# A transformer layer on eight cores: output halves in one run each, and every second weight chunk loaded by SP

## The chip, the cores and the metric

The kernel runs on the 8 cores of one Trainium2 chip. Each core computes one batch element of 4096 tokens on its own; nothing is exchanged between cores. The metric is the device time in microseconds of the slowest core.

## What is computed

One layer over x of shape (8, 4096, 1024), float32: attention and a feed-forward net (FFN), each with a layer norm before and after it. The FFN's weights are quantised to -1, 0 and 1 inside the kernel. Cut from the reference:

```python
def _quantize(W):
    gamma = jnp.mean(jnp.abs(W))
    return jnp.clip(jnp.round(W / (gamma + EPS)), -1.0, 1.0)

def _L0_ffn_ref(x, W1, b1, W2, b2):
    h = jax.nn.relu(jnp.einsum('bsd,fd->bsf', x, _quantize(W1)) + b1)   # 1024 -> 4096
    return jnp.einsum('bsf,df->bsd', h, _quantize(W2)) + b2             # 4096 -> 1024

# _L0_attn_ref: q, k, v = x @ W.T + b in 16 heads of 64; causal softmax; out @ Wo.T + bo
x = x + _layernorm(_L0_attn_ref(_layernorm(x), Wq, bq, Wk, bk, Wv, bv, Wo, bo))
x = x + _layernorm(_L0_ffn_ref(_layernorm(x), W1, b1, W2, b2))
```

## The kernel before

The program is written as one list of operations (`Sched.add`), each with its engine, what it reads and what it writes. Each engine executes its own operations in the order in which they were added, and waits on semaphores for the operations of other engines on which one depends. Dependencies go by keys, such as ("pSC",) for a whole accumulation buffer. The order of the work on an engine is therefore the order of the Python code. `Sched.barrier` puts a no-op on every engine that waits for everything before.

There are three stages, with a barrier between them.

1. Attention. It works through 8 groups of 512 tokens, twice (8 heads each time), and writes its result to a DRAM tensor OTS, split over tiles of 128 tokens. The sums of |W1| and |W2| are formed beside it.
2. Quantising. W1 and W2 are loaded in 32 chunks of 1 MB (128 partitions x 2048 float32), `quant_chunk`, lines 658 to 682. Chunk idx goes into the staging buffer s_wst[idx % 2]. The load is issued on POOL ("gp"). ScalarE then makes |w| times the scale (L670) and the sign (L674), both out of s_wst, and DVE makes the mask (L677) and the product (L680), which is the quantised weight in s_w1qT or s_w2qT. A buffer may be loaded again when L674 has read it. The load of Wo, s_woT, stands ahead of these loads on POOL.
3. Output projection and FFN, 16 windows of 2 tiles of 128 tokens. For window w the code is, in this order (lines 870 to 886; before the first window there is no previous one, and after the last one stage2a and both stage2b follow without the rest):

```python
stage1a(2 * w); stage1a(2 * w + 1)     # Wo
stage2a(prevw)                         # FFN, first layer, previous window
stage1ln(2 * w); stage1ln(2 * w + 1)   # layer norms
stage2b(prevw, 0)                      # FFN, second layer, even tile
stage1b(2 * w); stage1b(2 * w + 1)     # transposes
stage2b(prevw, 1)                      # FFN, second layer, odd tile
```

- stage1a (L765, L773): attention output times Wo, into pBA for the even tile and pBB for the odd one. These have 1024 columns, so two halves of 512 columns. A first matmul per half puts in the bias bo: its stationary operand is a row of ones with one partition, its result the bias on every row. Then come 8 matmuls per half over the contraction, c = 0 to 7.
- stage1ln: the chain `ln_chain` (L718 bn_stats of each half, L722, then L724 and L727 on ScalarE, L730 on DVE, L737 twice on ScalarE), the addition of x (L786), and a second ln_chain. It is work of DVE and ScalarE alone.
- stage1b: TensorE transposes the result in 8 blocks into pSA and pSB (L802); ScalarE copies them to s_ln3T (L810).
- stage2a: for each of 32 blocks of the hidden layer 8 matmuls of 256 columns, into pSA and pSB in turn (L822), and a relu on ScalarE (L828) into s_hT.
- stage2b: for one tile a bias matmul into pSC and one into pSD (L841), then 32 steps of the contraction, fc = 0 to 31, each with a matmul for the half in pSC and one for the half in pSD (L851). They depend on all 32 relus of stage2a. Then an ln_chain on pSC and pSD, the addition of s_x1 (L861), and the store of y, issued on SP.

In stage 2 SP issues nothing; in stage 3 it issues the loads of s_otr (L750) and the stores of y.

Of the kernel before, what the change touches and what calls it, by code (L numbers as in the profile page):

```python
# [16 lines left out]
DC = 8  # L17
FC = 32
# [116 lines left out]
def build_program(T=4096, debug=False):  # L135
# [3 lines left out]
    S = Sched()  # L139
# [28 lines left out]
    with st:  # L168
# [6 lines left out]
        pSC = st.enter_context(nc.psum_tensor("pSC", [128, 512], F32))  # L175
        pSD = st.enter_context(nc.psum_tensor("pSD", [128, 512], F32))
# [18 lines left out]
        def dma(eng, out_ap, in_ap, key, reads=(), writes=()):  # L195
            S.add(eng, lambda e, o=out_ap, i=in_ap: e.dma_start(o, i),
                  reads=reads, writes=writes, dma=key)
# [460 lines left out]
        def quant_chunk(idx, dr, rc, hh, col, dst):  # L658
            b = idx % 2
            wkey = ("w1q",) if col == 0 else ("w2q",)  # L660
            if hh is None:
                src = dr.rearrange("(c p) d -> p c d", p=128)[
                    :, 2 * rc:2 * rc + 2, :]
                s_in = s_wst[b][:].rearrange("p (c d) -> p c d", c=2)
            else:
                src = dr[rc * 128:(rc + 1) * 128, hh * 2048:(hh + 1) * 2048]
                s_in = s_wst[b][:]
            S.add("gp", lambda e, src=src, s_in=s_in: e.dma_start(s_in, src),
                  writes=[("wst", b)], dma="wst%d" % b)
            S.add("ac", lambda e, b=b, col=col: e.activation(  # L670
                s_abs[b][:], s_wst[b][:], AF.Abs,
                scale=s_gs[:, col:col + 1]),
                reads=[("wst", b), ("gs",)], writes=[("abs", b)])
            S.add("ac", lambda e, b=b: e.activation(  # L674
                s_sg[b][:], s_wst[b][:], AF.Sign),
                reads=[("wst", b)], writes=[("sg", b)])
            S.add("dv", lambda e, b=b: e.tensor_scalar(  # L677
                s_msk[b][:], s_abs[b][:], 0.5, None, ALU.is_gt),
                reads=[("abs", b)], writes=[("msk", b)])
            S.add("dv", lambda e, b=b, dst=dst: e.tensor_mul(  # L680
                dst, s_msk[b][:], s_sg[b][:]),
                reads=[("msk", b), ("sg", b)], writes=wkey)

        qi = 0
        for rc in range(8):
            for hh in range(2):
                dst = s_w1qT[:, rc * FF + hh * 2048: rc * FF + (hh + 1) * 2048]
                quant_chunk(qi, d_w1T, rc, hh, 0, dst)
                qi += 1
        for rc in range(16):  # L690
            dst = s_w2qT[:, 2 * rc * D: 2 * (rc + 1) * D]
            quant_chunk(qi, d_w2T, rc, None, 1, dst)
            qi += 1
# [21 lines left out]
        def ln_chain(b, srcs, out_ap, out_keys, out_srcs=None):  # L715
            rd = []
            for half, (ap, keys) in enumerate(srcs):
                S.add("dv", lambda e, b=b, ap=ap, half=half: e.bn_stats(  # L718
                    s_st12d[b][:, half * 6:half * 6 + 6], ap),
                    reads=list(keys), writes=[("dst12", b, half)])  # L720
                rd += list(keys)
            S.add("dv", lambda e, b=b: e.bn_aggr(s_st2d[b][:], s_st12d[b][:]),  # L722
                  reads=[("dst12", b, 0), ("dst12", b, 1)], writes=[("dst2", b)])
            S.add("ac", lambda e, b=b: e.activation(  # L724
                s_rstdd[b][:], s_st2d[b][:, 1:2], AF.Ln, bias=s_eps[:]),
                reads=[("dst2", b), ("eps",)], writes=[("drstd", b)])
            S.add("ac", lambda e, b=b: e.activation(  # L727
                s_rstdd[b][:], s_rstdd[b][:], AF.Exp, scale=-0.5),
                reads=[("drstd", b)], writes=[("drstd", b)])
            S.add("dv", lambda e, b=b: e.tensor_scalar(  # L730
                s_st2d[b][:, 0:1], s_st2d[b][:, 0:1], s_rstdd[b][:], -1.0,
                ALU.mult, ALU.mult),
                reads=[("dst2", b), ("drstd", b)], writes=[("dst2", b)])
            nsrc = out_srcs if out_srcs is not None else srcs
            for half, (ap, keys) in enumerate(nsrc):
                S.add("ac", lambda e, b=b, ap=ap, half=half, out_ap=out_ap:
                      e.activation(  # L737
                    out_ap[:, half * 512:(half + 1) * 512], ap, AF.Identity,
                    bias=s_st2d[b][:, 0:1], scale=s_rstdd[b][:]),
                    reads=list(keys) + [("dst2", b), ("drstd", b)],  # L740
                    writes=list(out_keys))
# [5 lines left out]
        def otr_load(t):  # L747
            if t >= NT:
                return
            S.add("sp", lambda e, t=t: e.dma_start(  # L750
                s_otr[t % 4][:].rearrange("p (a s) -> p a s", a=8),
                d_ots[:, t, :, :]),
                reads=[("OTS", pair, t // 4) for pair in range(8)],
                writes=[("otr", t % 4)], dma="otr%d" % (t % 4))

        def stage1a(t):
            tl = t % 2
            x4 = t % 4
            pA = pBA if tl == 0 else pBB
            pAk = "pBA" if tl == 0 else "pBB"  # L760
            otr_load(t + 2)
            dma("gp", s_xb2[tl][:], d_x[t * 128:(t + 1) * 128, :], "xb2%d" % tl,
                writes=[("xb2", tl)])
            for half in range(2):
                S.add("te", lambda e, pA=pA, half=half: e.matmul(  # L765
                    pA[:, half * 512:(half + 1) * 512], s_ones_r[:],
                    s_bo[0:1, half * 512:(half + 1) * 512],
                    start=True, stop=False),
                    reads=[("bo",), ("ones",)], writes=[(pAk,)])
            for c in range(DC):  # L770
                for half in range(2):
                    S.add("te", lambda e, pA=pA, half=half, c=c, x4=x4:
                          e.matmul(  # L773
                        pA[:, half * 512:(half + 1) * 512],
                        s_otr[x4][:, c * 128:(c + 1) * 128],
                        s_woT[:, c * D + half * 512: c * D + (half + 1) * 512],
                        start=False, stop=(c == DC - 1)),
                        reads=[("otr", x4), ("wo",)], writes=[(pAk,)])
# [56 lines left out]
        def stage2b(w, tl):  # L835
            t = 2 * w + tl
            x4 = t % 4
            for half in range(2):
                pO = pSC if half == 0 else pSD
                pOk = "pSC" if half == 0 else "pSD"  # L840
                S.add("te", lambda e, pO=pO, half=half: e.matmul(  # L841
                    pO[:, 0:512], s_ones_r[:],
                    s_b2[0:1, half * 512:(half + 1) * 512],
                    start=True, stop=False),
                    reads=[("b2",), ("ones",)], writes=[(pOk,)])
            for fc in range(FC):
                for half in range(2):
                    pO = pSC if half == 0 else pSD
                    pOk = "pSC" if half == 0 else "pSD"
                    S.add("te", lambda e, pO=pO, half=half, fc=fc, tl=tl:  # L850
                          e.matmul(  # L851
                        pO[:, 0:512],
                        s_hT[:, fc * 256 + tl * 128: fc * 256 + tl * 128 + 128],
                        s_w2qT[:, fc * D + half * 512:
                               fc * D + (half + 1) * 512],
                        start=False, stop=(fc == FC - 1)),
                        reads=hkeys + w2keys, writes=[(pOk,)])
            ln_chain(2 + tl,
                     [(pSC[:, 0:512], [("pSC",)]), (pSD[:, 0:512], [("pSD",)])],
                     s_outst[0][:], [("os", 0)])  # L860
            S.add("dv", lambda e, tl=tl, x4=x4: e.tensor_add(  # L861
                s_outst[0][:], s_outst[0][:], s_x1[x4][:]),
                reads=[("os", 0), ("x1", x4)], writes=[("os", 0)])
            dma("sp", d_y[t * 128:(t + 1) * 128, :], s_outst[0][:],
                "yst0", reads=[("os", 0)], writes=[("y", t)])
# [4 lines left out]
        for w in range(NW):  # L870
# [12 lines left out]
            prevw = w  # L883
        stage2a(prevw)
        stage2b(prevw, 0)
        stage2b(prevw, 1)

# [45 lines left out]
```

How the kernel before makes its waits and increments, by code:

```python
            def run(eng):  # L114
                clock = {}
                for op in engops:
                    for sname, val in sorted(op["waits"]):
                        if clock.get(sname, 0) < val:
                            eng.wait_ge(sems[sname], val)
                            clock[sname] = val
                    inst = op["fn"](eng)
                    if op["dma"] is not None:
                        inst.then_inc(sems["D" + str(op["dma"])], 16)
                    elif op["needed"]:
                        inst.then_inc(sems["E" + op["eng"]], 1)
```

## Time and profile before

| | us |
|---|---|
| time, median of 2 runs | 3428.02 (3426.15 to 3429.9) |
| time of the profiled execution | 3423.39 |
| its span on the slowest core, core 7 | 3421.9 |
| spans of the eight cores | 3403.1 to 3421.9 |
| TensorE (PE) busy | 2664.8 |
| ScalarE (ACT) busy | 1929.1 |
| VectorE (DVE) busy | 956.3 |
| GpSimd (POOL) busy | 125.4 |

The profiled execution's own time is 1.5 us over the span of its slowest core. Busy times are sums over the whole span; the three stages have different limits, so they are to be read by stage. The mean granted TensorE clock of the cores is 0.886 to 0.894 of full speed. The matmuls are pipelined: one of 512 columns is shown with 0.38 us, and the next one starts before it ends.

### The profile page before, as it was taken

The page shows a single profiled execution, that of the slowest core. Times are in us where ns is not written, and L with a number is a line of the kernel's source. Part 1 is how long each engine was busy: PE and PEld are TensorE (multiplying, and loading weights), DVE is VectorE, ACT ScalarE, POOL GpSimd, SP SyncE. Part 2 cuts the span into 40 slices and gives each one's busy share as a digit, 9 for nine tenths or more (in the row PEclk, how much of TensorE's full clock was granted, in tenths as well). Part 3 has the DMA queues.
Part 4 walks back from the last instruction along what each step waited for, and adds up shares of the span by engine and source line. Part 5 has one row for each costly group of instructions (what it writes and reads, how often), then busy time and mean ns, then how long its engine had stood idle before and what let it go on. Part 6 is the DMA issues. An engine that isn't in the chain of part 4 may idle for free.

```text
span 3421.9 us, 42201 instructions; the slowest of 8 cores (3403.1 to 3421.9 us)
## 1 busy us (share of the span) xinstructions
PE 2664.8 (78%) x14120; PEld 1185.9 (35%) x14120; DVE 956.3 (28%) x1688; ACT 1929.1 (56%) x2711; POOL 125.4 (4%) x205
## 2 busy tenths in 40 slices
PE   2467787787888778889798810499989999999898
PEld 0133222222222333233222200255555555555554
DVE  1565424314121554323210024311221121112211
ACT  2135575676888367777879957444343333444432
POOL 0000000000000000000000001000000000000000
PEclk9878798897999889999999955699999999999999
DMA  5332202202000111000000056300011010000100
GB/s 100 116 102 80 79 13 72 77 5 76 5 28 5 32 55 32 25 12 28 17 4 5 4 149 209 105 32 32 32 38 44 32 44 32 32 32 32 38 25 19
DMA packets 47234, 162.25 MB, mean 47 GB/s; under 512 B 5936, under 2 KB 6064, under 8 KB 44976
## 3 DMA queue, kind: packets, MB, share of 16 engines
q0 software_dynamic: 27872, 100.69, 10.3%
q1 hardware_dynamic: 19152, 58.85, 5.3%
q8 instruction: 120, 1.97, 0.2%
q14 instruction: 90, 0.74, 0.1%
HBM read 142.75 MB, written 25.17 MB: 49 GB/s over the span
## 4 chain that ended last, share of the span: by engine, by line
PE 51%; ACT 22%; issue 10%; DMA 8%; DVE 8%; ACTq 1%; DVEq 0%; POOL 0%; POOLq 0%; PEldq 0%; SPq 0%
ACT s_PT L513 10%; PE pSA L822 7%; PE pSB L822 7%; PE pSA L478 5%; PE pSC L851 4%; PE pSD L851 4%; PE pSB L478 3%; PE pBA L502 3%; PE pBB L502 3%; DMA s_gbuf<-w2T 2%; ACT s_PT L520 2%; PE pBA L773 2%; PE pSD L428 2%; DMA s_gbuf<-w1T 2%; DMA s_wst<-w1T 2%
## 5 line engine op out<-in xcount | busy, mean ns | idle before, releaser
L513 ACT ACTIVATE s_PT<-pBA,s_cneg 128x1024 bf16<-128x1024 f32 x512 | 581.3, 1135 | 262.9 <-PE pBA L502 262.2
L513 ACT ACTIVATE s_PT<-pBB,s_cneg 128x1024 bf16<-128x1024 f32 x448 | 509.0, 1136 | 15.0 <-PE pBB L502 14.7
L502 PE MATMUL pBA<-s_QT,s_KT 64*128 64x512 bf16 x1152 | 244.6, 415 | 247.2 <-ACT s_PT L513 231.0
L478 PE MATMUL pSA<-s_PT,s_V 128*128 128x512 bf16 x960 | 406.8, 424 | 17.1 <-DVE s_PT L530 16.3
L851 PE MATMUL pSC<-s_w2qT,s_hT 128*128 128x512 bf16 x1024 | 407.6, 398 | 2.9 <-ACT s_hT L828 2.9
L851 PE MATMUL pSD<-s_w2qT,s_hT 128*128 128x512 bf16 x1024 | 406.0, 396 | 0.0
L478 PE MATMUL pSB<-s_PT,s_V 128*128 128x512 bf16 x960 | 401.2, 418 | 0.1
L822 PE MATMUL pSA<-s_ln3T,s_w1qT 128*128 128x256 bf16 x2048 | 265.5, 272 | 3.2 <-ACT s_hT L828 3.2
L822 PE MATMUL pSB<-s_ln3T,s_w1qT 128*128 128x256 bf16 x2048 | 265.5, 272 | 0.0
L502 PE MATMUL pBB<-s_QT,s_KT 64*128 64x512 bf16 x1152 | 243.9, 415 | 23.1 <-ACT s_PT L520 5.0
L530 DVE TENSOR_TENSOR s_PT<-s_PT,s_tri 128x256 bf16<-128x256 bf16 x256 | 74.0, 292 | 668.8 <-ACT s_PT L513 561.7
L724 ACT ACTIVATE s_rstdd<-s_st2d,s_eps 128x1 f32<-128x1 f32 x96 | 27.7, 288 | 413.2 <-DVE s_st2d L722 413.0
L502 PEld LDWEIGHTS pBA<-s_QT,s_KT 64*128 64x128 bf16 x1152 | 66.0, 94 | 495.4 <-issue 490.1
L828 ACT ACTIVATE s_hT<-pSA,s_b1T 128x256 bf16<-128x256 f32 x256 | 121.4, 474 | 174.0 <-PE pSA L822 174.0
L822 PEld LDWEIGHTS pSA<-s_ln3T,s_w1qT 128*128 128x128 bf16 x2048 | 183.4, 97 | 48.2 <-issue 3.4
L822 PEld LDWEIGHTS pSB<-s_ln3T,s_w1qT 128*128 128x128 bf16 x2048 | 183.5, 97 | 41.1
L478 PEld LDWEIGHTS pSA<-s_PT,s_V 128*128 128x128 bf16 x960 | 93.2, 97 | 268.2 <-issue 268.2
L828 ACT ACTIVATE s_hT<-pSB,s_b1T 128x256 bf16<-128x256 f32 x256 | 121.4, 474 | 102.7 <-PE pSB L822 102.7
L730 DVE TENSOR_SCALAR s_st2d<-s_st2d,s_rstdd 128x1 f32<-128x1 f32 x96 | 20.5, 214 | 527.1 <-ACT s_rstdd L727 527.1
L502 PEld LDWEIGHTS pBB<-s_QT,s_KT 64*128 64x128 bf16 x1152 | 65.1, 94 | 279.6 <-issue 279.6
L765 PE MATMUL pBA<-s_bo,s_ones_r 1*128 1x512 bf16 x32 | 10.4, 408 | 188.4 <-DVE s_w2qT L680 188.4
L851 PEld LDWEIGHTS pSC<-s_w2qT,s_hT 128*128 128x128 bf16 x1024 | 103.9, 102 | 153.0 <-issue 45.3
(144 smaller groups left out, 3111.0 us busy)
## 6 DMA issues: line engine op xcount, KB each, us to landing
s_xb<-x SPq DMA_DIRECT2D x64, 512.0 KB, 4.0
s_gbuf<-w1T POOLq DMA_DIRECT2D x32, 512.0 KB, 5.5
s_gbuf<-w2T POOLq DMA_DIRECT2D x32, 512.0 KB, 4.9
s_wst<-w1T POOLq DMA_DIRECT2D x16, 1024.0 KB, 5.4
s_wst<-w2T POOLq DMA_DIRECT2D x16, 1024.0 KB, 5.4
s_xb<-x POOLq DMA_DIRECT2D x32, 512.0 KB, 3.9
y<-s_outst SPq DMA_DIRECT2D x32, 512.0 KB, 3.0
OTS<-s_OTst POOLq DMA_DIRECT2D x64, 128.0 KB, 2.4
```

The source lines that it names most:

```text
L428: S.add("te", lambda e, c=c, j=j, gpair=gpair, pp=pp: e.matmul(pp[:, 0:512], s_wkT[:, c * D + gpair * 128: c * D + gpair * 128 + 128], s_l ...
L478: par=par, c=c: e.matmul(pOT[:, 0:512], vsl, s_PT[bb][:, par * 512:(par + 1) * 512], start=(c == 0), stop=(c == nchunks - 1)),
L502: qb=qb: e.matmul(pST[:, par * 512:(par + 1) * 512], s_KT[par * 64: par * 64 + 64, pr * T + c * 128: pr * T + (c + 1) * 128], s_QT[qb][par ...
L513: S.add("ac", lambda e, pST=pST, bb=bb, pg=pg: e.activation(s_PT[bb][:], pST[:], AF.Exp, bias=s_cneg[:, 48 + pg:49 + pg], scale=0.125), re ...
L520: lo=lo: e.activation(s_PT[bb][:, par * 512 + lo:(par + 1) * 512], pST[:, par * 512 + lo:(par + 1) * 512], AF.Exp, bias=s_cneg[:, 48 + pg: ...
L530: S.add("dv", lambda e, sl=sl, t2=t2: e.tensor_mul(sl, sl, t2), reads=[("PT", bb), ("tri",)], writes=[("PT", bb)])
L724: S.add("ac", lambda e, b=b: e.activation(s_rstdd[b][:], s_st2d[b][:, 1:2], AF.Ln, bias=s_eps[:]), reads=[("dst2", b), ("eps",)], writes=[ ...
L730: S.add("dv", lambda e, b=b: e.tensor_scalar(s_st2d[b][:, 0:1], s_st2d[b][:, 0:1], s_rstdd[b][:], -1.0, ALU.mult, ALU.mult), reads=[("dst2 ...
L773: e.matmul(pA[:, half * 512:(half + 1) * 512], s_otr[x4][:, c * 128:(c + 1) * 128], s_woT[:, c * D + half * 512: c * D + (half + 1) * 512] ...
L822: e.matmul(ph[:, 256:512], s_w1qT[:, c * FF + fc * 128: c * FF + (fc + 1) * 128], s_ln3T[:, c * 512 + wpar * 256: c * 512 + wpar * 256 + 256],
L828: S.add("ac", lambda e, ph=ph, fc=fc: e.activation(s_hT[:, fc * 256:(fc + 1) * 256], ph[:, 256:512], AF.Relu, bias=s_b1T[:, fc:fc + 1]), r ...
L851: e.matmul(pO[:, 0:512], s_hT[:, fc * 256 + tl * 128: fc * 256 + tl * 128 + 128], s_w2qT[:, fc * D + half * 512: fc * D + (half + 1) * 512 ...
```

## The change

In stage 2 the loads of odd chunks are issued on SP instead of POOL. In stage1a the contraction loop is moved inside the loop over the halves: bias and 8 matmuls of the first half, then bias and 8 of the second. In stage2b likewise: bias and 32 matmuls into pSC, then bias and 32 into pSD. No operation is added or removed, and the orders of DVE and ScalarE are as before.

```diff
@@ quant_chunk
-            S.add("gp", lambda e, src=src, s_in=s_in: e.dma_start(s_in, src),
+            S.add("gp" if b == 0 else "sp",
+                  lambda e, src=src, s_in=s_in: e.dma_start(s_in, src),
                   writes=[("wst", b)], dma="wst%d" % b)
@@ stage1a
                     s_bo[0:1, half * 512:(half + 1) * 512],
                     start=True, stop=False),
                     reads=[("bo",), ("ones",)], writes=[(pAk,)])
-            for c in range(DC):
-                for half in range(2):
+                for c in range(DC):
                     S.add("te", lambda e, pA=pA, half=half, c=c, x4=x4:
                           e.matmul(
                         pA[:, half * 512:(half + 1) * 512],
@@ stage2b
                     s_b2[0:1, half * 512:(half + 1) * 512],
                     start=True, stop=False),
                     reads=[("b2",), ("ones",)], writes=[(pOk,)])
-            for fc in range(FC):
-                for half in range(2):
-                    pO = pSC if half == 0 else pSD
-                    pOk = "pSC" if half == 0 else "pSD"
+                for fc in range(FC):
                     S.add("te", lambda e, pO=pO, half=half, fc=fc, tl=tl:
                           e.matmul(
                         pO[:, 0:512],
```

TensorE's instructions at the start of stage 3, where the first two tiles are multiplied with Wo (s_bo is the bias, s_otr the attention output; in the changed kernel the bias matmul is on line 766):

```order
-L765 MATMUL pBA<-s_bo,s_ones_r 128x512 x2
-L773 MATMUL pBA<-s_woT,s_otr 128x512 x16
-L765 MATMUL pBB<-s_bo,s_ones_r 128x512 x2
-L773 MATMUL pBB<-s_woT,s_otr 128x512 x16
+L766 MATMUL pBA<-s_bo,s_ones_r 128x512
+L773 MATMUL pBA<-s_woT,s_otr 128x512 x8
+L766 MATMUL pBA<-s_bo,s_ones_r 128x512
+L773 MATMUL pBA<-s_woT,s_otr 128x512 x8
+L766 MATMUL pBB<-s_bo,s_ones_r 128x512
+L773 MATMUL pBB<-s_woT,s_otr 128x512 x8
```

One of each tile's two bias matmuls has moved from the tile's start to its middle. TensorE's instructions of stage2b for an even tile in the changed kernel, between the last matmuls of stage2a and the transposes of stage1b (s_b is the bias b2):

```order
 L822 MATMUL pSB<-s_ln3T,s_w1qT 128x256 x8
 L841 MATMUL pSC<-s_b,s_ones_r 128x512
 L848 MATMUL pSC<-s_w2qT,s_hT 128x512 x32
 L841 MATMUL pSD<-s_b,s_ones_r 128x512
 L848 MATMUL pSD<-s_w2qT,s_hT 128x512 x32
 L802 MATMUL pSA<-s_ident,s_xb_0 128x128 x4
```

Before, both bias matmuls stood first, and 32 pairs of one matmul into pSC and one into pSD followed them; the bias of pSD now stands behind pSC's 32. SP's instructions from the end of stage 1 to the start of stage 3:

```order
 L196 DMA s_xb<-x 128x1024 x64
-L72 NO_OP x2
-L750 DMA s_otr<-OTS 128x1024 x6
+L72 NO_OP
+L669 DMA s_wst<-w1T 128x2048 x8
+L669 DMA s_wst<-w2T 128x2x1024 x8
+L72 NO_OP
+L751 DMA s_otr<-OTS 128x1024 x6
```

The 16 loads of odd chunks stand between SP's two barrier no-ops, where nothing stood before.

## Rows read from the trace of the kernel before

**Rows 1.** Busy time by stage: stretch, length, each engine (instructions), clock, DMA share, GB/s.
```profile
1990.00:2171.00 181.00, 0.00 (x0) 0.00 (x0) 78.46 (x64) 121.41 (x64) 20.64 (x33) 0.50 0.61 197
2171.00:3421.90 1250.90, 1133.24 (x7040) 668.59 (x7040) 238.91 (x448) 471.78 (x960) 16.94 (x32) 0.93 0.10 34
```

**Rows 2.** Timeline of the quantising stage: start, length, engine, line, what [idle before <-releaser].
```profile
2143.65 0.70 POOL L668 DMA_DIRECT2D s_wst<-w2T  x1 [4.85 <-DMA s_wst<-w2T]
2143.70 2.00 ACT L670 ACTIVATE s_abs<-s_wst,s_gs 128x2048 f32<-128x2048 f32 x1 [0.61 <-DMA s_wst<-w2T]
2145.61 1.89 ACT L674 ACTIVATE s_sg<-s_wst 128x2048 bf16<-128x2048 f32 x1
...
2148.07 0.70 POOL L668 DMA_DIRECT2D s_wst<-w2T  x1 [3.71 <-ACT s_sg L674]
2149.30 2.00 ACT L670 ACTIVATE s_abs<-s_wst,s_gs 128x2048 f32<-128x2048 f32 x1 [1.80 <-DMA s_wst<-w2T]
```

**Rows 3.** Timeline around an even tile's stage2b, the end of one window.
```profile
2697.22 0.47 ACT L828 ACTIVATE s_hT<-pSB,s_b1T 128x256 bf16<-128x256 f32 x1 [0.40 <-PE pSB L822]
...
2711.43 0.38 PE L851 MATMUL pSD<-s_w2qT,s_hT 128*128 128x512 bf16 x1
...
2712.71 0.21 DVE L730 TENSOR_SCALAR s_st2d<-s_st2d,s_rstdd 128x1 f32<-128x1 f32 x1 [0.86 <-ACT s_rstdd L727]
...
2713.16 0.70 DVE L718 BATCH_NORM_STATS2 s_st12d<-pSC 128x6 f32<-128x512 f32 x1 [0.24 <-issue]
...
2713.78 0.68 DVE L718 BATCH_NORM_STATS2 s_st12d<-pSD 128x6 f32<-128x512 f32 x1
...
2718.33 1.09 PE L802 MATMUL pSA<-s_ident,s_xb 128*128 128x128 f32 x4 [5.64 <-ACT s_ln3T L810]
```

**Rows 4.** TensorE's waits in stage 3: us in total, times, longest us.
```profile
PE pSA L802 <- ACT s_ln3T L810: 90.1, 16, 7.4
...
PE pSC L841 <- ACT s_outst L737: 3.8, 1, 3.8
PE pSA L822 <- ACT s_hT L828: 3.2, 1, 3.2
PE pSC L851 <- ACT s_hT L828: 2.9, 16, 0.2
...
PE pSD L841 <- ACT s_outst L737: 0.6, 1, 0.6
```

**Rows 5.** Timeline: DVE's last operation of stage2b and SP's store of y.
```profile
2717.80 1.22 DVE L861 TENSOR_TENSOR s_outst<-s_outst,s_x 128x1024 f32<-128x1024 f32 x1 [1.96 <-ACT s_outst L737]
...
2719.11 0.34 SPq L196 DMA_DIRECT2D y<-s_outst  x1
```

**Rows 6.** The page's DMA issues: engine, count, KB each, median us from issue to landing.
```profile
s_xb<-x SPq DMA_DIRECT2D x64, 512.0 KB, 4.0
...
s_wst<-w2T POOLq DMA_DIRECT2D x16, 1024.0 KB, 5.4
```

**Rows 7.** Timeline of TensorE in the attention stage: eight matmuls into one bank.
```profile
437.17 1.89 PE L428 MATMUL pSD<-s_ln1T,s_wkT 128*128 128x512 bf16 x8
```

**Rows 8.** Timeline of TensorE from stage2b's last matmul into stage1a.
```profile
2736.63 0.38 PE L851 MATMUL pSD<-s_w2qT,s_hT 128*128 128x512 bf16 x1
2736.94 0.60 PE L765 MATMUL pBA<-s_bo,s_ones_r 1*128 1x512 bf16 x2
2737.47 3.63 PE L773 MATMUL pBA<-s_woT,s_otr 128*128 128x512 bf16 x16
```

**Rows 9.** TensorE in four stretches at half clock: PE busy (instructions), clock, DMA, GB/s.
```profile
2564.54:2571.37 6.83, 5.69 (x17) 0.50 0.47 149
2639.63:2649.87 10.24, 8.55 (x24) 0.50 0.30 104
...
sum 34.14, PE 26.78; mean PE 6.69
```

**Rows 10.** The same of the stretch after the 3.2 us wait at the end.
```profile
3349.60:3353.01 3.41, 3.21 (x16) 0.50 0.37 154
```

## The prediction

> **What bounds the kernel now.** I read the busy time by stage first [rows 1], because a share over the whole span mixes three stages. The attention stage runs to 1990 us and the change doesn't touch it. From 1990 to 2171 us the weights are quantised: TensorE does nothing, ScalarE is busy 121 of 181 us, and the 16 DMA engines 0.61 of the time. From 2171 us to the end TensorE is busy 1133 of 1251 us. So the transfers are to be read in the second stretch, TensorE's order in the third.
>
> Quantising [rows 2]: a chunk of an even number is issued on POOL at 2143.65, and ScalarE starts on it at 2149.30, 5.65 us later. Two activations (L670 to L674 and the 1.89 of L674) take 3.8 us, and POOL issues into the same buffer 0.56 us after the second ends (2145.61 + 1.89 = 2147.50, issue at 2148.07). One buffer thus comes round in 5.65 + 3.8 + 0.56 = 10.0 us, two chunks per round, 5.0 us a chunk; 32 chunks fill the stage. ScalarE has 7.7 us of work in those 10.0, so the loop of each buffer is the bound, not ScalarE and not POOL's queue: issues of the two buffers stand 4.4 us apart and each costs POOL 0.7.
>
> The third stage [rows 3, 4]: the timeline of one window shows who waits at the end of each window. The last relu of the first FFN layer starts at 2697.22. Only then is ScalarE free for the two chains of layer norms (stage1ln), which run on DVE and ScalarE alone. Meanwhile TensorE does stage2b for the even tile; its last matmul starts at 2711.43. The last DVE operation of stage1ln comes at 2712.71, and bn_stats of stage2b's pSC starts behind it at 2713.16, pSD's at 2713.78. ScalarE's copy of pSA comes behind that whole chain, and TensorE goes on at 2718.33, after 5.64 us of waiting. That is the wait that the list of waits has 16 times, 90.1 us in all [rows 4], and it is by far TensorE's largest in this stage. So each window is a TensorE-bound part (from the transposes through stage2b of the odd tile, Wo and stage2a) and a part bound by DVE and ScalarE.
>
> **The change, part by part.** It has three parts.
>
> 1. Odd chunks are issued on SP. Nothing else is in SP's queue between the two barriers, so nothing is late behind them; the even chunks' loop on POOL stays 10.0 us, and ScalarE takes the chunks in turns. On SP the issue follows its releaser faster: DVE ends at 2717.80 + 1.22 = 2719.02 and SP issues at 2719.11, 0.09 us, against 0.56 on POOL [rows 2, 5]. The odd loop may so lose 0.47 us a round, but it then only waits for ScalarE behind the even chunk: I take 0. If those 0.47 did count in 16 rounds: -7.5 us. How long 1 MB takes when SP issues it no row shows; 512 KB take 4.0 us there, and 1 MB takes 5.4 from POOL [rows 6]. Between 4.0 and twice that, 8.0: the nearest row is POOL's with the same bytes, so 5.4, and the round stays. ScalarE starts 0.25 us after a landing (5.65 - 5.4), so at 8.0 the odd loop would be 0.09 + 8.0 + 0.25 + 3.8 = 12.1 us, 2.1 more in 16 rounds: +34 us.
>
> The Trainium skill says that DMAs of several issuing engines run on the same 16 DMA engines and that issuing from several saves only sequencer time (DMA: Bandwidth & Descriptors, "Issuing engines are not separate DMA queues"). That agrees with my 0. The same page gives a first byte after 0.6 us from SP and 1 us from POOL; were that 0.4 us to count in each of the 16 rounds, an estimate by this page would be -6.4 us.
>
> 2. Wo (L773): per tile, the bias matmul and 8 matmuls of one half, then the same for the other half. Both halves are under one key, pBA or pBB, so bn_stats waits for the last matmul as before: no gain. The number of matmuls and of weight loads is unchanged. What changes is how often TensorE goes from a bias matmul (one row of weights) to a full one and back. The steady step of 512 columns is 0.216 us, also with eight in a row into one bank: (1.89 - 0.38)/7 [rows 7]. Into the bias: 2736.94 - 2736.63 = 0.31, 0.09 over the step. Out of it: 2737.47 - 2736.94 = 0.53 for two, 0.10 over [rows 8]. An inserted bias costs 0.19 us beyond its own 0.216. Before there was one such place per tile, now there are two: +0.19 us a tile, +0.38 a window, on TensorE's bound part.
>
> 3. Second FFN layer (L851): 1 + 32 matmuls into pSC, then 1 + 32 into pSD, instead of alternating. Again one bias is inserted: +0.19 a tile. For the even tile a further 0.22 comes: now the pSD bias fits into the 0.18 us wait for the last relu, afterwards it stands behind pSC's 32. In return pSC is complete 33 steps earlier, 7.1 us, and its bn_stats (0.62 between the two starts) could run early. For the even tile DVE isn't there: it comes to bn_stats at 2713.16, behind stage1ln, when both banks were done anyway (2711.43 + 0.38 = 2711.81) [rows 3]. So no gain; nor a loss, because the 0.41 us of delay ends pSD at 2712.2, inside 5.64 us of waiting and before DVE wants it. For the odd tile the layer norm is behind Wo's 8 us, so its earlier end is worth nothing either, and the 0.19 is on TensorE's path.
>
> Sum per window: 2 x 0.19 (Wo) + 0.19 (odd tile) = 0.57 us; 15 windows from the second on: +8.6. The first pair of Wo tiles is waited for by DVE: +0.2. At the end nothing overlaps [rows 4]: three chains (before the last stage2a's relu, 3.2 us waited; between the last two stage2b, 3.8; at the very end) become shorter by one bn_stats, 3 x 0.62 = -1.9. Between the last two stage2b, pSC's matmuls no longer wait for pSD's copy (0.6), and one switch comes in: -0.4. The last even tile pays its 0.41 in the open. End: -1.9. Total 8.6 + 0.2 - 1.9 = +6.9 us.
>
> The clock adds a width. In every window it is at half (0.50, 1.2 GHz) after the wait, until TensorE has been busy again for 5.7 to 8.6 us, mean 6.7 [rows 9]; half of that is lost. Waits shrink from 5.64 to 5.2 us, and the wait of only 3.2 us near the end was followed by half clock too [rows 4, 10], so I expect it in all windows still. But its length varies, and a shifted window can fall on short or long ones: 15 x (5.7 - 6.7)/2 = -7.5 to 15 x (8.6 - 6.7)/2 = +14. I take no shift and keep both ends.
>
> The profiled execution took 3423.4 us, 1.5 over its span: 3430.3. The median shown is 4.6 above it, 3428.0; the comparison will be with such a median, so 3434.9.
>
> **Rivals.**
> - The earlier bn_stats pays in every tile (that is what pSC's 7 us of head start offers): 32 x 0.62 = -20, with the 48 switches (+9) -11, time 3417. The chain rows speak against it, DVE arrives late [rows 3]. Chance 0.12.
> - The clock no longer falls after the shorter wait: 15 x 6.7/2 = -50, time 3385 with the forecast's +6.9. Against it: half clock after 3.2 us. Chance 0.03.
> - The change does nothing measurable, for the bias switch is an effect of that one place (the last product before it, or a new bank), not of the row count: 3428.0 - 1.9 = 3426. For it: only transitions that also change the bank are seen; against it, pSC to pSD changes the bank at 0.216 too. Chance 0.15.
> - Slower by a transfer: 1 MB issued on SP takes 8.0 us rather than 5.4; place s_wst of odd chunks, +34, time 3469. It decides from 5.9 us on, where the odd loop (0.09 + x + 0.25 + 3.8) passes 10.0. For it: two of SP's 512 KB transfers; against: latency is part of each. Chance 0.10.
> - Slower by more: 33 matmuls in a row into one bank could run slower than 8 do. 68 us (2%) would need 33 ns in each of 2048. Against it, the 8 in a row [rows 7]. Chance 0.02.
>
> On the switch the Trainium skill has a rule that speaks against the change: going to another tiling mode drains TensorE (TensorEngine Tiling (Array Packing), "Key Properties"). Whether one row of weights counts as another mode it doesn't say; the rows show 0.10 us a switch. If every switch cost a full drain, an estimate from the matmul's 0.38 against its step of 0.216 is 0.16, so 0.33 an insertion, +15 in the windows instead of +8.6: 3441.
>
> **How the numbers follow.** Forecast (+6.9 by the bias switches) 0.58, the rivals 0.12, 0.03, 0.15, 0.10, 0.02. The range takes the clock's width and the transfer's lower end: 3434.9 - 7.5 (clock) - 7.5 (issue on SP) is 3420, and above 3434.9 + 14 (clock) is 3449, to which I add 3 for a slightly slower transfer: 3452. About 2% (68 us) is what can be told from no change; only the clock case comes near below and only the bank case above, with a tail of the transfer: faster 0.02, same 0.94, slower 0.04.
>
> **What would show it.** Right: in the timeline a gap of 0.31 before each bias matmul (L766, L841) and 0.31 behind, twice a tile; DVE's bn_stats on pSC of the even tile still just ahead of pSD's; the waits for ScalarE's s_ln3T at 5.2 us, some 84 in total; half clock 15 times; chunks of s_wst still every 10.0 us a pair. Wrong: bn_stats of pSC long before pSD's in the even tile with TensorE resuming earlier; steps over 0.22 us inside the 32; a landing time over 5.9 us on SP; a stage from 1990 to 2171 that is longer or shorter by more than 8 us.

## The result and the profile after

The changed kernel takes 3405.4 us (median of 11 runs) against 3425.3 us for the kernel before on the same chips (10 runs). The ratio of the two, over undisturbed runs alone (in the others a die ran at a lower clock), is 0.994, interval 0.993 to 0.995: faster by 0.6%, 20 us. That is clear of the scatter, though under the 2% that the prediction took as what can be told from no change. The prediction was 3434.9 us in a range from 3420 to 3452; the kernel went the other way and lies 15 us below the range.

Which stage gained is read first. The means over the eight cores, from the last matmul of the attention stage to the first of stage 3 and from there to the end: quantising 186.3 us before and 185.6 after; stage 3 1251.3 before and 1233.9 after. The attention stage, which is the same code, differs between cores of one execution by 16 us, so a span of one core says little; the stage does. Busy time by stage of the changed kernel's slowest core (columns as in rows 1):

```profile
1987.00:2168.00 181.00, 1.04 (x3) 0.31 (x4) 78.48 (x64) 119.89 (x64) 11.88 (x19) 0.50 0.60 201
2168.00:3400.30 1232.30, 1120.41 (x7039) 661.46 (x7037) 240.74 (x448) 471.67 (x960) 15.86 (x30) 0.95 0.10 34
```

Against [rows 1], ScalarE and DVE do the same work; TensorE's matmuls of this stage, the first three of which lie in the first stretch here, are 1.04 + 1120.41 = 1121.4 us, 12 us less than the 1133.2 of before, over the same number of them, and its clock has gone from 0.93 to 0.95. Fewer matmuls cannot be the reason; faster ones can.

The timeline of TensorE at the restart after the wait, in the changed kernel (start, length, what, wait before it):

```profile
2709.45 1.09 PE L802 MATMUL pSA<-s_ident,s_xb 128*128 128x128 f32 x4 [5.24 <-ACT s_ln3T L810]
2710.33 1.06 PE L802 MATMUL pSB<-s_ident,s_xb 128*128 128x128 f32 x4
2711.33 0.60 PE L841 MATMUL pSC<-s_b,s_ones_r 1*128 1x512 bf16 x1
2711.86 7.54 PE L848 MATMUL pSC<-s_w2qT,s_hT 128*128 128x512 bf16 x32
2719.34 0.38 PE L841 MATMUL pSD<-s_b,s_ones_r 1*128 1x512 bf16 x1
2719.66 7.08 PE L848 MATMUL pSD<-s_w2qT,s_hT 128*128 128x512 bf16 x32
2726.67 0.39 PE L766 MATMUL pBA<-s_bo,s_ones_r 1*128 1x512 bf16 x1
2726.99 1.90 PE L773 MATMUL pBA<-s_woT,s_otr 128*128 128x512 bf16 x8
2728.82 0.39 PE L766 MATMUL pBA<-s_bo,s_ones_r 1*128 1x512 bf16 x1
```

The two things to see: from a run's last matmul to a bias 0.31 to 0.32 us and from the bias to the next run 0.32 (2726.99 - 2726.67), as predicted; and the run into pSC takes 7.54 us, the run into pSD at full clock 7.08, so only about 0.5 us of the first run was still lost to a low clock. The same stretches in both kernels, TensorE busy, clock, DMA, GB/s; first the kernel before, whose restart is at 2718.33:

```profile
2718.33:2721.80 3.47, 3.47 (x12) 0.50 0.37 151
2721.80:2724.90 3.10, 3.10 (x8) 0.50 0.51 172
```

and the changed kernel, restart at 2709.45:

```profile
2709.45:2713.00 3.55, 3.55 (x13) 0.52 0.36 148
2713.60:2717.00 3.40, 3.40 (x17) 1.00 0.38 145
```

TensorE is busy without a pause in all four. Before, it runs at 1.2 GHz for 6.6 us after the restart; now it is back at 2.4 GHz after less than 4.

The waits of TensorE in stage 3, to be held against [rows 4]:

```profile
PE pSA L802 <- ACT s_ln3T L810: 84.1, 16, 7.4
PE pSC L848 <- ACT s_hT L828: 6.4, 16, 0.4
...
PE pSC L841 <- ACT s_outst L738: 3.4, 1, 3.4
PE pSA L822 <- ACT s_hT L828: 2.8, 1, 2.8
```

The wait for the copy is 84.1 in total, where 84 was predicted. DVE takes up pSC's statistics only behind stage1ln, as before, although pSC was complete 8 us earlier (2688.94 + 7.07 = 2696.01, statistics at 2704.29):

```profile
2688.94 7.07 PE L848 MATMUL pSC<-s_w2qT,s_hT 128*128 128x512 bf16 x32 [0.40 <-ACT s_hT L828]
...
2703.83 0.21 DVE L731 TENSOR_SCALAR s_st2d<-s_st2d,s_rstdd 128x1 f32<-128x1 f32 x1 [0.86 <-ACT s_rstdd L728]
...
2704.29 0.70 DVE L719 BATCH_NORM_STATS2 s_st12d<-pSC 128x6 f32<-128x512 f32 x1 [0.24 <-PE pSB L802]
...
2704.90 0.68 DVE L719 BATCH_NORM_STATS2 s_st12d<-pSD 128x6 f32<-128x512 f32 x1
```

The quantising loop: even chunks on POOL, odd ones on SP.

```profile
2119.49 0.70 POOL L669 DMA_DIRECT2D s_wst<-w2T  x1 [9.51 <-ACT s_sg L675]
...
2124.98 2.00 ACT L671 ACTIVATE s_abs<-s_wst,s_gs 128x2048 f32<-128x2048 f32 x1 [2.35 <-DMA s_wst<-w2T]
2126.89 1.89 ACT L675 ACTIVATE s_sg<-s_wst 128x2048 bf16<-128x2048 f32 x1
2128.69 1.99 ACT L671 ACTIVATE s_abs<-s_wst,s_gs 128x2048 f32<-128x2048 f32 x1
2129.35 0.70 POOL L669 DMA_DIRECT2D s_wst<-w2T  x1 [9.15 <-ACT s_sg L675]
```

A round is 2129.35 - 2119.49 = 9.9 us, 10.0 before. The odd chunk (ScalarE at 2128.69) now waits for nothing: it has landed while the even one was worked on. All that is left of ScalarE's idle time, 2.35 us a round, is the wait for the even chunk on POOL. Landing times from the list of DMA issues of the changed kernel:

```profile
s_wst<-w2T POOLq DMA_DIRECT2D x8, 1024.0 KB, 5.3
s_wst<-w2T SPq DMA_DIRECT2D x8, 1024.0 KB, 5.0
```

### The profile page after: what moved, and what is told of

Its sections match the earlier page's. It is cut to its first block, busy times and chain, and to the rows that moved or that the text cites. A ratio compares the mean times of both kernels' runs of the same rounds, so it can differ in the third digit from the quotient of the medians.

```text
span 3400.3 us, 42201 instructions; the slowest of 8 cores (3383.2 to 3400.3 us)
## 1 busy us (share of the span) xinstructions
PE 2645.8 (78%) x14120; PEld 1179.0 (35%) x14120; DVE 958.1 (28%) x1688; ACT 1927.2 (57%) x2711; POOL 115.6 (3%) x189
## 4 chain that ended last, share of the span: by engine, by line
PE 51%; ACT 21%; issue 10%; DVE 8%; DMA 8%; ACTq 1%; DVEq 0%; POOL 0%; POOLq 0%; PEldq 0%; SPq 0%
ACT s_PT L513 10%; PE pSA L822 7%; PE pSB L822 7%; PE pSA L478 5%; PE pSC L848 4%; PE pSD L848 4%; PE pSB L478 3%; PE pBA L502 3%; PE pBB L502 3%; ACT s_PT L520 2%; DMA s_gbuf<-w2T 2%; PE pBA L773 2%; DMA s_gbuf<-w1T 2%; PE pSD L428 2%; PE pSD L446 2%
## 5 line engine op out<-in xcount | busy, mean ns | idle before, releaser
L848 PE MATMUL pSC<-s_w2qT,s_hT 128*128 128x512 bf16 x1024 | 237.8, 392 | 6.4 <-ACT s_hT L828 6.4
L848 PE MATMUL pSD<-s_w2qT,s_hT 128*128 128x512 bf16 x1024 | 226.6, 379 | 0.0
```

The costliest lines, as they stand in the source:

```text
L848: e.matmul(pO[:, 0:512], s_hT[:, fc * 256 + tl * 128: fc * 256 + tl * 128 + 128], s_w2qT[:, fc * D + half * 512: fc * D + (half + 1) * 512 ...
```

## The experiments

For each experiment the table gives what the records of the granted clock and TensorE's timeline show in its profile, over the 8 cores and the 15 restarts per core from the second window on: when after the restart the half clock ends, and the mean period from restart to restart. The third column is the period less half of the second, what the window would take without the half clock; it is worked out so, and is used below as the window's own length. Stage 3 is the mean of the cores.

| kernel | half clock ends, us after restart: mean (range) | period | own length | stage 3 |
|---|---|---|---|---|
| before | 6.9 (5.5 to 8.9) | 76.1 | 72.6 | 1251.3 |
| changed | 3.9 (3.4 to 6.0) | 75.2 | 73.2 | 1233.9 |
| sp_only | 6.9 (5.5 to 8.8) | 76.1 | 72.6 | 1252.2 |
| wo_only | 7.4 (5.5 to 8.9) | 76.7 | 73.0 | 1261.0 |
| ffn_only | 4.6 (4.0 to 6.5) | 75.2 | 72.9 | 1236.6 (cores 0 to 3) |
| ffn_biasfirst | 6.9 (5.5 to 8.9) | 76.1 | 72.6 | 1250.4 |
| bias_last | 5.0 (2.8 to 6.1) | 75.0 | 72.5 | 1235.5 |
| full_bias | 5.3 (2.7 to 6.1) | 74.8 | 72.1 | 1231.1 |
| dup_bias | 7.4 (5.5 to 8.9) | 76.8 | 73.0 | 1260.2 |
| dup_full | 4.5 (4.0 to 6.4) | 75.1 | 72.9 | 1235.7 |
| after_full | 5.3 (2.7 to 6.1) | 74.8 | 72.1 | 1227.0 |
| copy_early | 8.0 (5.5 to 8.9) | 74.7 | 70.7 | 1229.5 |
| copy_early_full | 6.2 (3.6 to 8.3) | 72.8 | 69.7 | 1199.2 |

In ffn_only's profile cores 4 and 5 had a clock of 0.81 in part of the end and took 1252.5 and 1254.8 us in stage 3, the others 1234 to 1238; its stage 3 is the mean of cores 0 to 3. Where the clock falls only after the restart (every window with half clock in the two copy_early kernels, half of dup_full's, a quarter of the changed kernel's), the own length comes out too short in that window, by up to 1.4 us; by the duration of the half clock itself it is 73.1 in dup_full, 71.5 in copy_early and 70.6 in copy_early_full. In copy_early_full 8 of the 120 windows have no half clock and count as 0 in the mean. dup_bias and dup_full have only the executions of their profiles to go by and no ratio.

The theories: A, the runs of 32 matmuls into one bank, with new weights in each, bring the clock back sooner; B, what matters is that one bias matmul less, on a single row, stands just behind the restart; C, any longer window shifts the restart to where the half clock is short; and that SP's loads bring the gain. Two rivals came later: D, the runs are needed beside the moved bias; E, it is the delay of the run behind the bias matmuls that counts, whatever their rows.

**One part at a time.** sp_only: the first hunk of the change alone.

```diff
-            S.add("gp", lambda e, src=src, s_in=s_in: e.dma_start(s_in, src),
+            S.add("gp" if b == 0 else "sp",
+                  lambda e, src=src, s_in=s_in: e.dma_start(s_in, src),
```

> Only the loads of odd chunks on SP, TensorE's order as before. All theories of the gain in stage 3 give no difference: ratio 1.000 (0.998 to 1.002), the quantising stage within 2 us of before (186 us on the mean of the cores), stage 3 at 1251 us, half clock until 5.5 to 8.8 us after each restart of TensorE. The rival, that SP's loads bring the 20 us: ratio 0.994 and a stage some 15 us shorter.

Measured: ratio 1.0004 (0.998 to 1.002), quantising 186.1 us, stage 3 1252.2. The loads on SP give nothing that can be measured. wo_only: the second hunk alone.

```diff
-            for c in range(DC):
-                for half in range(2):
+                for c in range(DC):
```

> Only Wo half by half (part 2). Theory A (the runs of stage2b make the clock come back sooner after the restart) and B (a bias matmul less in the restart does): no gain, one bias switch a tile, +0.38 us a window, +6 us, ratio 1.002; the half clock ends 5.5 to 8.8 us after the restart as before. Theory C (any longer window shifts the restart to where the half-clock stretch is short; the order in stage2b is of no matter): about -15 us, ratio 0.995 to 0.996, with stretches of 3.4 to 5.7 us.

Measured: ratio 1.003 (1.002 to 1.004), slower by 10 us. The window's own length grew by 0.4, two switches of 0.19; the other 0.25 of the period came from longer stretches at half clock (7.4 in place of 6.9). Theory C, for any longer window, is out: this one didn't shorten the stretches, and none ended before 5.5 us. ffn_only: the third hunk alone.

```diff
-            for fc in range(FC):
-                for half in range(2):
-                    pO = pSC if half == 0 else pSD
-                    pOk = "pSC" if half == 0 else "pSD"
+                for fc in range(FC):
```

> Only the second FFN layer half by half (part 3). Theories A and B: half clock ends 3.4 to 5.7 us after the restart, stage 3 about 15 to 23 us shorter than 1251 (the changed kernel's 1234, less Wo's 0.38 a window unless the stretches grow by as much), ratio 0.993 to 0.995. Theory C: here the window grows by only 0.19, a shift that gives anything from 0 to -15.

Measured: ratio 0.997 (0.995 to 0.998), stage 3 1236.6, stretches of 4.0 to 6.5 us. In stage 3 this part has 14.7 of the 17.4 us, and the same period as the changed kernel, 75.2. The ratio, though, shows only 11 us of 20 and misses the 0.993 to 0.995 that was expected; which of the two is nearer the truth no run here decides.

**What in it.** ffn_biasfirst keeps the runs but leaves both bias matmuls at the start, as before.

```diff
-            for fc in range(FC):
-                for half in range(2):
-                    pO = pSC if half == 0 else pSD
-                    pOk = "pSC" if half == 0 else "pSD"
+            for half in range(2):
+                pO = pSC if half == 0 else pSD
+                pOk = "pSC" if half == 0 else "pSD"
+                for fc in range(FC):
```

> In stage2b both bias matmuls first, as before, then 32 matmuls into pSC and 32 into pSD. Theory A (in the run each matmul brings other weights, or one bank is written in a run; that makes the clock come back sooner): half clock ends 3.4 to 5.7 us after the restart, stage 3 at 1228 to 1236 us, ratio about 0.993 to 0.995. Theory B (the second bias matmul, one row of weights, just after the restart keeps the clock low): no gain, 5.5 to 8.8 us and 1250 us as before, ratio 0.999 to 1.001.

Measured: ratio 0.998 (0.994 to 1.002), which alone decides nothing. The profile does. TensorE at the restart of ffn_biasfirst:

```profile
2717.17 1.09 PE L802 MATMUL pSA<-s_ident,s_xb 128*128 128x128 f32 x4 [5.69 <-ACT s_ln3T L810]
2718.05 1.06 PE L802 MATMUL pSB<-s_ident,s_xb 128*128 128x128 f32 x4
2719.05 0.60 PE L841 MATMUL pSC<-s_b,s_ones_r 1*128 1x512 bf16 x1
2719.45 0.63 PE L841 MATMUL pSD<-s_b,s_ones_r 1*128 1x512 bf16 x1
2720.01 8.86 PE L851 MATMUL pSC<-s_w2qT,s_hT 128*128 128x512 bf16 x32
```

The run takes 8.86 us, 1.3 more than the changed kernel's 7.54, though it is the same run; over all windows the stretches are those of the kernel before to 0.02 us. Theory A is out. The run into one bank is neither faster nor slower than alternating (periods 76.1 and 76.1). bias_last goes at it from the other side: it alternates as before and has both bias matmuls at the end.

```diff
-                    start=True, stop=False),
-                    reads=[("b2",), ("ones",)], writes=[(pOk,)])
...
-                        start=False, stop=(fc == FC - 1)),
+                        start=(fc == 0), stop=False),
                         reads=hkeys + w2keys, writes=[(pOk,)])
+            for half in range(2):
+                pO = pSC if half == 0 else pSD
+                pOk = "pSC" if half == 0 else "pSD"
+                S.add("te", lambda e, pO=pO, half=half: e.matmul(
+                    pO[:, 0:512], s_ones_r[:],
+                    s_b2[0:1, half * 512:(half + 1) * 512],
+                    start=False, stop=True),
+                    reads=[("b2",), ("ones",)], writes=[(pOk,)])
```

> The kernel before, alternating between pSC and pSD as before, but with both bias matmuls of stage2b at the end of the 64 instead of the start. Theory B (bias matmuls of one row just after the restart keep the clock low for longer): half clock ends 5.5 us or sooner after the restart, mostly 3 to 5, stage 3 at 1225 to 1236 us, ratio 0.992 to 0.996. Rival D (a matmul run into one bank is also needed, beside the moved bias): no gain, stretches of 5.5 to 8.8 us, 1250 us.

Measured: ratio 0.996 (0.994 to 0.997), stage 3 1235.5. Moving the bias is enough, without any run, so rival D is out. It costs no inserted switch, but its stretches are longer than the changed kernel's (5.0), so the two come out alike.

**Is it the single row, or the delay?** dup_bias is ffn_only with pSC's bias issued twice; dup_full has in that place a full matmul.

```diff
+                if half == 0:
+                    S.add("te", lambda e, pO=pO: e.matmul(
+                        pO[:, 0:512], s_ones_r[:], s_b2[0:1, 0:512],
+                        start=True, stop=True),
+                        reads=[("b2",), ("ones",)], writes=[(pOk,)])
```

> Part 3 of the change alone, with the bias matmul of pSC issued twice (the second overwrites the first, so the result is the same). Theory B and rival E: as many bias matmuls at the restart as before, so half clock ends 5.5 to 8.8 us after it again, stage 3 at 1255 to 1262 us on the mean of the cores. If only the order of the banks or the period counted: short stretches, about 1238.

```diff
+                if half == 0:
+                    S.add("te", lambda e, pO=pO, tl=tl: e.matmul(
+                        pO[:, 0:512], s_hT[:, tl * 128: tl * 128 + 128],
+                        s_w2qT[:, 0:512], start=True, stop=True),
+                        reads=hkeys + w2keys, writes=[(pOk,)])
```

> Part 3 alone, with one full matmul (128 rows, 512 columns) put ahead of pSC's bias, which overwrites it. It delays the run as the second bias did, with all rows. Theory B (the single row is the reason): short stretches, 3.4 to 5.7 us, as with part 3 alone; stage 3 about 1244 (two tiles by 0.3 to 0.4 us a window more than 1238). Rival E (the delay of the run is the reason): 5.5 to 8.8 us, 1258 or more.

Measured: dup_bias 1260.2 in stage 3, stretches of 5.5 to 8.9; dup_full 1235.7 (about 1244 was expected), stretches of 4.0 to 6.4. First a restart of dup_bias (at 2799.42), the second 3.4 us behind it:

```profile
2802.80:2806.20 3.40, 3.40 (x10) 0.50 0.56 154
```

Then dup_full, the timeline of a restart at which the clock was at half from the start, and the clock behind it:

```profile
2791.41 1.09 PE L802 MATMUL pSA<-s_ident,s_xb 128*128 128x128 f32 x4 [4.29 <-ACT s_ln3T L810]
...
2793.14 0.63 PE L842 MATMUL pSC<-s_w2qT,s_hT 128*128 128x512 bf16 x1
2793.71 0.60 PE L846 MATMUL pSC<-s_b,s_ones_r 1*128 1x512 bf16 x1
2794.24 5.97 PE L853 MATMUL pSC<-s_w2qT,s_hT 128*128 128x512 bf16 x23
```

```profile
2796.40:2799.80 3.40, 3.40 (x17) 1.00 0.21 86
```

One single-row matmul more, with the same result in pSC, brings the long stretches back; one full matmul more doesn't. The run of 32 starts 2.83 us after the restart in both (2794.24 - 2791.41 here), as in the kernel before, so rival E's delay is not the reason. The two single-row matmuls behind the transposes are. One thing more differs between the two: dup_full waits 4.4 us before its restart, dup_bias 5.1, and in 66 of dup_full's 120 windows the clock falls only after it. In the 54 where it was at half from the start the stretches ended at 4.3 to 6.4 us, mean 4.8, and ffn_only waits as long as dup_bias (5.1) with stretches of 4.6 on the mean; so the shorter wait is not the reason either. full_bias keeps the kernel before and gives all bias matmuls 128 rows, of which 127 are zero.

```diff
-        s_bo = st.enter_context(nc.sbuf_tensor("s_bo", [1, D], BF16))
-        s_b2 = st.enter_context(nc.sbuf_tensor("s_b2", [1, D], BF16))
+        s_bo = st.enter_context(nc.sbuf_tensor("s_bo", [128, D], BF16))
+        s_b2 = st.enter_context(nc.sbuf_tensor("s_b2", [128, D], BF16))
+        s_ones_f = st.enter_context(nc.sbuf_tensor("s_ones_f", [128, 128], BF16))
...
+        S.add("dv", lambda e: e.memset(s_bo[:], 0.0), writes=[("bo",)])
...
-                    pO[:, 0:512], s_ones_r[:],
-                    s_b2[0:1, half * 512:(half + 1) * 512],
+                    pO[:, 0:512], s_ones_f[:],
+                    s_b2[:, half * 512:(half + 1) * 512],
```

> The order of the kernel before, but the bias matmuls of Wo and of stage2b use all 128 rows (a stationary tile of ones, the bias in row 0 of a tile that is zero elsewhere); the sum is the same. Theory B, with the single row as the reason: no gap of 0.1 us at the switches and short half-clock stretches (5 us or less); stage 3 some 20 to 30 us under 1251, ratio 0.991 to 0.994. Rival E (two matmuls more before stage2b's run, of any rows, put the run too late): the gaps go (3 x 0.19 a window: about 9 us) but the stretches stay at 5.5 to 8.8, ratio 0.997.

Measured: ratio 0.995 (0.993 to 0.997), where 0.991 to 0.994 was expected, and stage 3 1231.1, within what was expected. The long stretches (over 6.1 us) are gone, but the mean, 5.3, is above the "5 us or less" of theory B. And the gaps are gone, as TensorE's timeline of full_bias between stage2b and Wo shows, to be read against [rows 8]:

```profile
2726.86 0.38 PE L855 MATMUL pSD<-s_w2qT,s_hT 128*128 128x512 bf16 x1
2727.08 0.59 PE L769 MATMUL pBA<-s_bo,s_ones_f 128*128 128x512 bf16 x2
2727.51 3.62 PE L777 MATMUL pBA<-s_woT,s_otr 128*128 128x512 bf16 x16
```

2727.08 - 2726.86 = 0.22 and 2727.51 - 2727.08 = 0.43 for two, where it was 0.31 and 0.53. So the 0.1 us of each switch belongs to the single row too, not to the bank or the place.

Fewer single-row matmuls don't always mean a shorter stretch: with none behind the restart it is 5.0 (bias_last) and 5.3 us (full_bias), with one 3.9 to 4.6. Nor is the 3.9 of the changed kernel there from the start: the first of the 15 stretches ends 5.2 to 6.0 us after its restart, those from the fourth on 3.4 to 4.0. What the variants show is that two single-row matmuls bring the long stretches; how long the short ones are goes with the window's own length, as the last section says.

**Looking for a version that beats both.** after_full is the changed kernel with full_bias's edit.

> The changed kernel with all bias matmuls of Wo and stage2b on 128 rows. The switches' gaps go: 4 insertions of 0.19 on TensorE's path a window become none, -0.75 us a window, against the changed kernel's 1234 us stage 3 some 5 to 12 us less (1222 to 1229), ratio 0.990 to 0.993 to before. If the clock stretches lengthen by as much as the period shrinks (as they did between the variants so far, whose periods lie at 74.9 to 75.2 us): 1231 to 1234 and ratio 0.994.

Measured: ratio 0.995 (0.993 to 0.997), stage 3 1227.0. Its stage 3 is 7 us shorter than the changed kernel's, but its time isn't better than the changed kernel's 0.994, nor in the 0.990 to 0.993 that was expected. It has an own length of 72.1 where the changed kernel has 73.2, but stretches of 5.3 where it has 3.9. Of the 1.1 us saved 0.7 went into the half clock.

copy_early changes what bounds the window. ScalarE's copy of the even tile's transposes stood behind the even tile's layer norm of stage2b; it is put ahead of it.

```diff
             if prevw is not None:
                 stage2b(prevw, 0)
             stage1b(2 * w)
+            if prevw is not None:
+                stage2ln(prevw, 0)
             stage1b(2 * w + 1)
             if prevw is not None:
                 stage2b(prevw, 1)
+                stage2ln(prevw, 1)
```

Here stage2b has only the matmuls, and stage2ln what followed them.

> The changed kernel with ScalarE's copies of the even tile (L810) put ahead of the even tile's layer norm of stage2b. The wait of TensorE's odd transposes ends with the copy, so if it is that chain on DVE and ScalarE that sets it, the 5.2 us become 2.5 to 3. Then the half clock comes later or not at all: stage 3 shorter by 15 x 2.4 = 36 us at least, and by up to 25 more if the clock stays; ratio 0.983 to 0.990 if the odd stage2b doesn't wait for the later layer norm. Rival: it waits there instead (pSC is read by the delayed layer norm), and the gain is under 10 us, ratio 0.991 to 0.994.

Measured: ratio 0.994 (0.992 to 0.996), the same as the changed kernel and outside the 0.983 to 0.990 expected. The waits of TensorE in it:

```profile
PE pSA L802 <- ACT s_ln3T L810: 42.4, 16, 7.4
PE pSC L841 <- ACT s_outst L738: 21.1, 16, 3.4
```

The 84.1 us of waits have become 42.4, and 21.1 less 3.4 are new, for the later layer norm: 24 us less waiting. Stage 3 gained 4. The ratio is that of the rival, but not by its mechanism alone: the wait for the later layer norm took 18 of the 42 us. The rest went into the clock: it now falls after the restart and comes back 8.0 us behind it, and a stretch at half clock lasts 6.4 us in place of 3.9, which is 15 x (6.4 - 3.9)/2 = 19 us. One such restart, at 2707.99:

```profile
2707.99:2711.40 3.41, 2.19 (x11) 0.69 0.61 159
2711.40:2714.80 3.40, 3.40 (x10) 0.50 0.72 282
```

copy_early_full joins the two.

> As copy_early, with the bias matmuls on 128 rows. By the gaps alone 0.75 us a window less than copy_early, 11 us; if its stretches at half clock are short or absent then too, ratio 0.979 to 0.987. If the period sticks: the same as copy_early.

Measured: 3373.6 us, ratio 0.986 (0.984 to 0.988) to before, stage 3 1199.2 us. It beats both kernels. Its waits:

```profile
PE pSA L806 <- ACT s_ln3T L814: 46.9, 16, 7.4
PE pSC L845 <- ACT s_outst L742: 21.1, 16, 3.4
```

It waits no less than copy_early, and its stage 3 is 30 us shorter. The bias matmuls on 128 rows, which alone gave 20 in the kernel before and 7 in the changed one, give 30 here, about half of it by a shorter own length (71.5 to 70.6, where 0.75 was expected by the gaps), about half by stretches at half clock of 4.6 us in place of 6.4.

## Why the prediction was wrong

**Right, and shown.** Quantising: 0 was taken for the SP loads, and sp_only measured 1.0004 (0.998 to 1.002); the even chunks' loop still sets the round. 1 MB lands in 5.0 us from SP, so the slow-transfer rival (it decides from 5.9) is out. The switches: 3 x 0.19 = 0.57 a window was predicted, the window's own length went from 72.6 to 73.2; in wo_only 0.38 was predicted and 0.4 measured. That early statistics of the even tile are worth nothing: DVE came to pSC at the same point of its chain. The waits, 84.1 in place of 84, and half clock in every one of the 15 windows.

**Wrong: the step on the clock.** "It varies" was seen, and the sum was made with "I take no shift": the half-clock stretch was held to be a property of the wait ahead of it, which hardly changes. It depends as much on what TensorE does behind it. Of the two single-row bias matmuls that stood behind the restart the change takes one away, and the half clock ends 3.9 us after the restart in place of 6.9. Between the 15 restarts lie 14 periods, for which the prediction's 0.57 us makes +8.0. They measured 14 x (0.57 - (6.9 - 3.9)/2) = -13 us; 14 x (75.21 - 76.09) = -12.3 gives nearly the same. The width allowed for it had its lower end at 5.7 us, the shortest stretch seen in the rows, so 3.9 lay outside it.

**Missized: the end.** Predicted -1.9; from the last restart on the cores took 95.7 us before and 90.5 after, -5.2. The two chains in the middle saved 0.4 us each (3.8 to 3.4, 3.2 to 2.8) and not 0.62, for before DVE had already begun pSC's statistics when pSD's last matmul was running. The wait of 0.6 for pSD's copy is gone. The last chain saved nothing that can be seen: from the last matmul to the end 8.8 us before, 8.9 after. Three switches and a bias in the open took 0.8 back. Together that is -0.5. The last restart's own stretch ends 3.9 us after it in place of 6.5, -1.3. And in the kernel before, each of the two waits was followed by 3.4 us at half clock, 72 and 24 us before the end, on all cores; in the changed kernel both are missing on all cores, 2 x 1.7 = -3.4. These parts make -5.2.

The last of them isn't shown to come from the change's shorter waits. [rows 10] showed one of the two stretches, and the prediction read it as a sign that a short wait lowers the clock. The wait before the last stage2a is 2.81 us in the changed kernel and in after_full. In the changed kernel the clock behind it stays at 1.00 (core 1; first TensorE's row, then the clock):

```profile
3331.81 1.03 PE L822 MATMUL pSA<-s_ln3T,s_w1qT 128*128 128x256 bf16 x8 [2.81 <-ACT s_hT L828]
```

```profile
3332.00:3336.00 4.00, 4.00 (x39) 1.00 0.32 131
```

In after_full it is at half behind the same wait, on six of the eight cores (here core 5), and in copy_early and copy_early_full on all eight:

```profile
3333.70 1.18 PE L826 MATMUL pSA<-s_ln3T,s_w1qT 128*128 128x256 bf16 x6 [2.81 <-ACT s_hT L832]
```

```profile
3334.20:3337.40 3.20, 3.20 (x17) 0.50 0.39 164
```

The wait of 3.4 us between the last two stage2b has half clock behind it on six cores in copy_early, on two in copy_early_full and on none in after_full. So the length of a wait alone doesn't say whether the clock falls, and these 3.4 us of gain are luck as far as the runs show.

Sum: -12.3 between the restarts, -5.2 behind the last and 0.0 ahead of the first (90.4 us in both) make -17.5; measured in stage 3: -17.4. Of the 29.5 us between 3434.9 and 3405.4 another 2.7 are the kernel before, which measured 3425.3 in this comparison and not the 3428.0 that the forecast started from.

## What to carry to other kernels

Where TensorE waits in every iteration, look at the matmuls just behind the wait before counting them as free. In this kernel it paid to leave no more than one single-row matmul (a bias, a row of ones) there, by moving the other or by giving all of them 128 rows with zeros, which cost no more here and spared 0.1 us at each switch. Don't add up waits saved and switches saved before looking at the granted clock behind each restart; here the half clock swallowed 0.7 of the 1.1 us a window that after_full saved and 19 of copy_early's 24 us, and gave 22 us to the changed kernel. Test whether a reorder works by its stages on all cores' profiles, since here the unchanged attention stage moved by as much as the effect.

## What was not expected of the hardware

- With two single-row matmuls of 512 columns behind the 8 transposes of a restart the clock stayed at half for 5.5 to 8.9 us (before, sp_only, wo_only, ffn_biasfirst, dup_bias); with one it went up after 3.4 to 6.5 (changed, ffn_only, dup_full), with none after 2.7 to 6.1 (bias_last, full_bias, after_full). TensorE was busy without a pause in the stretches shown of before, ffn_biasfirst, dup_bias, dup_full and the changed kernel, so its busy time doesn't tell them apart. Why the number matters so much, when both together take 1.0 us (2719.05 to 2720.01 in ffn_biasfirst), no run here shows.
- Periods drew together: windows with own lengths from 72.1 to 73.2 us ran with periods of 74.8 to 75.2 (bias_last, full_bias, after_full, ffn_only, dup_full and the changed kernel). Among them, what was saved in the window came back as a longer stretch at half clock: 3.9 us at 73.2, 5.3 at 72.1. What holds the period there no experiment tested. copy_early still ran at 74.7; only copy_early_full left that level, for 72.8.
- Shorter waits didn't keep the clock up. In copy_early_full TensorE waits about 2.6 us and then 1.2, and half clock still follows in 112 of 120 windows; it only comes later, after the restart.
- A switch between single-row and full matmuls costs 0.1 us each way; between full matmuls of other banks, lines and weights it costs nothing (0.22).
